# Splitting every group of a selective scan by pairs of states between TensorE and GpSimd, on eight Trainium2 cores

### What is the reference?

```python
def _mamba(x, win, wconv, bconv, wx, wdt, bdt, Alog, Dp, wout):
    u, z = jnp.split(x @ win.T, 2, axis=-1)
    ...                                     # u = silu(causal conv of 4 taps over time)
    dbc = u @ wx.T                          # dt (64 columns), Bm (16), Cm (16)
    delta = jax.nn.softplus(dt @ wdt.T + bdt)
    A = -jnp.exp(Alog)
    dA = jnp.exp(delta[..., None] * A)
    dBu = (delta * u)[..., None] * Bm[:, :, None, :]
    def step(h, t):
        dA_t, dBu_t, C_t = t
        h = dA_t * h + dBu_t
        return (h, jnp.einsum('bdn,bn->bd', h, C_t))
    ...                                     # y = sum over states, + u * Dp
    return (y * jax.nn.silu(z)) @ wout.T

s = concat([mamba_f(xn), flip(mamba_b(flip(xn)))]) @ wproj.T + bproj
g = silu(relu(xn @ Wq1.T + b1) @ Wq2.T + b2)
out = x + s * g                             # xn = layernorm(x)
```

### What does the change do?

Every group is now split in the same way. The first half (2 states) has its input from TensorE in PSUM (`times_b` of TensorE) and its decay in SBUF; the second has its input from GpSimd in SBUF (`times_b` of GpSimd) and its decay in PSUM. The product with C of the first half is GpSimd's (`times_c` there, now in every group), that of the second half VectorE's, 1024 columns instead of 2048. Decays and inputs that stand in SBUF are made three groups ahead of their scan. The copy of a group's last states for the next chunk is ScalarE's in all groups. The diagonal matrices of B come by DMA, from a zeroed scratch in HBM whose diagonals are written once a chunk (`store_dg`, `load_d`); ScalarE no longer builds them. `duT` has two buffers, and some semaphores and buffers are shared.

```diff
-        def diagB_sl(j):
-            return ring5(Bsl, j * NG)
+        def diagB_sl(j, g):
+            return ring5(Bsl, j * NG + g)[:, 0:1024]
+
+        def bcast_sl(j, g):
+            return ring5(Bsl, j * NG + g)[:, 1024:2048]
+
+        def dg_tile(g):
+
+            return dg_scr[g, 0:P * 1024].rearrange("(p c) -> p c", p=P)
+
+        def dg_diag(g, n):
+
+            return dg_scr[g].rearrange("(t c) -> t c", c=1025)[:, 0:1024] \
+                .rearrange("t (k m c) -> m k t c", k=4, m=2)[n, :, :, 0]
...
-            def b_of_group0(s, p_):
+            def times_b(G):
+                s, g = divmod(G, NG)
+                if s >= NSTEP:
+                    return
                 j, et = divmod(s, NET)
-                pi = 2 * s * NG + p_
-                o = (pi % 2) * 1024
                 cr = carried(s)
-                taken_out(pe, "duT", s)
+                if g == 0:
+                    taken_out(pe, "duT", s)
                 if et == 0:
                     if j == 0:
-                        pe.wait_ge(diagB0_done, 2)
+                        pe.wait_ge(diagB0_done, g + 1)
                     else:
-                        pe.wait_ge(diagB_done, 16 * j)
-                if pi >= 2:
-                    pe.wait_ge(scanned, pi - 1)
+                        pe.wait_ge(ld_D[g % 2], d_turn(j, g))
+                if G >= 1:
+                    pe.wait_ge(scanned, 2 * G - 1)
                 else:
-                    pe.wait_ge(free[2 * pi], uses[2 * pi])
-                    pe.wait_ge(free[2 * pi + 1], uses[2 * pi + 1])
-                if cr:
+                    pe.wait_ge(free[0], uses[0])
+                    pe.wait_ge(free[1], uses[1])
+                if cr and g == 0:
                     pe.wait_ge(acar_done, fix_no(s) + 1)
                 for k in range(4):
                     for n in range(2):
-                        i = 8 * p_ + 2 * k + n
-                        mm = pe.matmul(out=ps[:, o + n * TC + k * P:o + n * TC + (k + 1) * P],
-                                       lhsT=duT[:, k * P:(k + 1) * P],
-                                       rhs=diagB_sl(j)[:, i * P:(i + 1) * P],
+                        i = 2 * k + n
+                        mm = pe.matmul(out=ps[:, n * TC + k * P:n * TC + (k + 1) * P],
+                                       lhsT=ring(duT, s, 2)[:, k * P:(k + 1) * P],
+                                       rhs=diagB_sl(j, g)[:, i * P:(i + 1) * P],
                                        start=(k == 0), stop=(k == 3 and not cr))
                 if cr:
                     for n in range(2):
-                        t0 = o + n * TC + first(s)
+                        t0 = n * TC + first(s)
+                        a0 = GN * g + n
                         mm = pe.matmul(out=ps[:, t0:t0 + 1], lhsT=ident[:],
-                                       rhs=acar_sl(s)[:, 2 * p_ + n:2 * p_ + n + 1],
-                                       start=False, stop=True)
+                                       rhs=acar_sl(s)[:, a0:a0 + 1], start=False, stop=True)
                 mm.then_inc(b_product, 1)
...
-                    pe.wait_ge(c0_done, 2 * s + 2)
-                else:
-                    pe.wait_ge(c_done, c_no(G))
+                pe.wait_ge(pc_done, G + 1)
+                pe.wait_ge(c_done, G + 1)
...
-                b_of_group0(s, 1)
                 if s in (1, 2):
                     for i in range(4 * s + 4, 4 * s + 8):
                         turn_x(i, MB)
+                times_b(G0 + 1)
                 if s >= 1:
                     sum_states(G0 - 1)
-                if more:
-                    turn_du(s + 1, coming(s, 14))
                 units(s, 0)
                 if s + 2 < NSTEP:
                     delta_in(s + 2)
+                if more:
+                    turn_du(s + 1, None)
+                times_b(G0 + 2)
+                sum_states(G0)
+                total(s, "1")
+                units(s, 1)
                 for a, bk in zip(us, (MU, MB)):
                     project("u", a, bk)
                 if jd == 2 * NCH - 1:
                     dt_b_c(jd, MU)
-                total(s, "1")
                 if jd is not None and jd < 2 * NCH - 1:
                     dt_b_c(jd, MB)
-                units(s, 1)
+                times_b(G0 + 3)
+                sum_states(G0 + 1)
                 units(s, 2)
-                sum_states(G0)
                 total(s, "2")
-                sum_states(G0 + 1)
                 if more:
                     project("z", s + 1, MU)
                 for a, bk in zip(us, (MC, MB)):
                     convolve(a, bk)
                 total(s, "3")
-                if more:
-                    b_of_group0(s + 1, 0)
+                times_b(G0 + 4)
                 sum_states(G0 + 2)
                 units(s, 3)
                 total(s, "3b")
...
-            def diag_b(j, part):
-                q = j * NG
-                if part == 0:
-                    act.wait_ge(bT_done, j + 1)
-                    if q >= 5:
-                        act.wait_ge(b_done, b_no(((q - 5) // NG * NET + NET - 1) * NG + NG - 1, 1))
-                    else:
-                        complete(act, "u", 9)
-                for i in range(8 * part, 8 * part + 8):
-                    pr, r = divmod(i, 8)
-                    c = NS * (r // 2) + 2 * pr + r % 2
-                    act.activation(out=diagB_sl(j)[:, i * P:(i + 1) * P], in_=ident[:],
-                                   func=AF.Identity, scale=bT[:, c:c + 1]).then_inc(diagB_done, 1)
...
-            def decay(G, *ns):
+            def decay(G, p_):
                 s, g = divmod(G, NG)
+                if s >= NSTEP:
+                    return
                 j, et, fwd, c, half = info(s)
-                if g == 0 and ns[0] == 0:
+                if g == 0 and p_ == 0:
                     act.wait_ge(delta_done, s + 1)
                     act.wait_ge(far_set, s + 1)
-                    if G >= 4:
-                        act.wait_ge(y_summed, G - 3)
-                for n in ns:
-                    pi = 2 * G + n // 2
+                if p_ == 0 and G >= 4:
+                    act.wait_ge(y_summed, G - 3)
+                if p_ == 1 and G >= 1:
+                    act.wait_ge(scanned, 2 * G)
+                elif p_ == 1:
+                    act.wait_ge(free[2], uses[2])
+                    act.wait_ge(free[3], uses[3])
+                for n in (2 * p_, 2 * p_ + 1):
                     col = half * 256 + et * NS + g * GN + n
-                    if g == 0:
-                        dst = ring(hb_sl(G), n, GN)
-                    else:
-                        dst = bank(2 * (pi % 2) + n % 2)
-                        if n % 2 == 0:
-                            act.wait_ge(scanned, pi - 1)
-                    act.activation(out=dst, in_=ring(delta, s, 3), func=AF.Exp,
-                                   scale=A_sb[:, col:col + 1]).then_inc(exp_done, 1)
+                    act.activation(out=bank(n) if p_ else ring(hb_sl(G), n, GN),
+                                   in_=ring(delta, s, 3), func=AF.Exp,
+                                   scale=A_sb[:, col:col + 1]) \
+                        .then_inc(exp_ps if p_ else exp_hb, 1)
...
+                keep_carry(G0 - 1)
+                decay(G0, 1)
                 if s >= 1:
                     for a in u_tiles(s - 1):
                         silu_u(a)
                     silu_z(s)
                     evac(s, "silu")
                 evac(s, "0")
+                if s == 1:
+                    act.wait_ge(diagB0_done, NG)
                 if s in (1, 2):
                     rstd(s + 1)
                     for i in range(4 * s + 4, 4 * s + 8):
                         put_x(i)
-                decay(G0 + 1, 0, 1)
+                decay(G0 + 3, 0)
+                keep_carry(G0)
+                decay(G0 + 1, 1)
+                if s + 2 < NSTEP:
+                    delta_exp(s + 2)
                 if more:
-                    put_du(s + 1, newb)
-                keep_carry(G0)
-                decay(G0 + 1, 2, 3)
+                    put_du(s + 1, None)
                 evac(s, "1")
                 sweep(s, "1")
-                decay(G0 + 2, 0, 1)
-                if s + 2 < NSTEP:
-                    delta_exp(s + 2)
+                decay(G0 + 4, 0)
+                keep_carry(G0 + 1)
+                decay(G0 + 2, 1)
                 evac(s, "1b")
                 for a in us:
                     put_u(a)
                 if jd == 2 * NCH - 1:
                     put_dbc(jd)
-                keep_carry(G0 + 1)
-                decay(G0 + 2, 2, 3)
-                decay(G0 + 3, 0, 1)
-                evac(s, "2")
-                if oldb is not None:
-                    diag_b(oldb, 1)
-                sweep(s, "2")
                 if s + 2 < NSTEP:
                     delta_ln(s + 2)
                     if carried(s + 2):
                         carry_factor(s + 2)
```

(238 more changed lines are left out.)

105 lines of the change are left out of this document (47 added, 58 removed).

### Where does the old version spend its time?

The page is one execution under the profiler, slowest core; times in us unless marked ns, Lnnn a source line. Parts: engine busy times, 40 slices in busy tenths (PEclk is TensorE's granted clock), DMA queues, the critical chain, the costliest instruction groups (busy, mean ns, idle before and its releaser), DMA issues.

```text
span 3186.7 us, 48595 instructions; the slowest of 8 cores (3161.1 to 3186.7 us)
## 1 busy us (share of the span) xinstructions
PE 2384.1 (75%) x12100; PEld 1081.7 (34%) x12100; DVE 3010.0 (94%) x2003; ACT 2565.4 (81%) x4366; POOL 2383.9 (75%) x1745
## 2 busy tenths in 40 slices
PE   5566777777776677777878878787878878687786
PEld 2222332333332233233333333333333333333332
DVE  4699998999999999999999999999999999999997
ACT  3578998889998999978888888878897777766672
POOL 1478876777777888788887777787788887777773
PEclk9778998899987888789999999999999989898997
DMA  9568776655774545522242222322232243644434
GB/s 192 169 149 193 167 162 163 146 141 156 188 192 118 152 117 146 169 83 89 80 128 85 94 83 84 123 86 88 81 115 87 85 139 102 198 123 159 133 115 129
DMA packets 324302, 415.05 MB, mean 130 GB/s; under 512 B 75456, under 2 KB 249920, under 8 KB 312512
## 3 DMA queue, kind: packets, MB, share of 16 engines
q1 hardware_dynamic: 300288, 376.65, 39.5%
q0 software_dynamic: 22736, 34.90, 7.6%
q10 hardware_dynamic: 1008, 0.40, 0.1%
HBM read 378.35 MB, written 76.81 MB: 143 GB/s over the span
## 4 chain that ended last, share of the span: by engine, by line
DVE 32%; issue 24%; PE 21%; ACT 16%; DMA 4%; DVEq 1%; POOL 1%; SPq 1%; ACTq 0%; POOLq 0%
DVE hb L1318 21%; ACT ps L1105 6%; DVE hb L1337 6%; PE ps L791 4%; PE ps L817 4%; PE ps L669 4%; ACT hb L1105 2%; PE ps L843 2%; DMA wp_scr<-ev 2%; DVE yb L1344 1%; PE ps L752 1%; PE ps L806 1%; PE ps L952 1%; DMA win<-win_sl_f 1%; ACT arena L1152 1%
## 5 line engine op out<-in xcount | busy, mean ns | idle before, releaser
L1529 POOL TENSOR_TENSOR hb<-du,Bsl 128x1024 bf16<-128x1024 bf16 x768 | 1631.4, 2127 | 321.5 <-DVE hb L1337 231.0
L1318 DVE TENSOR_TENSOR_SCAN hb<-ps,hb 128x1024 bf16<-128x1024 f32 x768 | 1716.4, 2272 | 21.7 <-ACT ps L1105 20.9
L1105 ACT ACTIVATE ps<-delta,A_sb 128x512 f32<-128x512 bf16 x1536 | 990.2, 683 | 155.5 <-DVE hb L1318 151.9
L791 PE MATMUL ps<-hb,ident 128*128 128x512 bf16 x2048 | 584.6, 419 | 509.5 <-DVE hb L1337 474.6
L1318 DVE TENSOR_TENSOR_SCAN hb<-hb,ps 128x1024 bf16<-128x1024 bf16 x256 | 580.7, 2268 | 9.9 <-PE ps L752 6.8
L1543 POOL TENSOR_TENSOR hb<-hb,Csl 128x1024 bf16<-128x1024 bf16 x256 | 537.8, 2121 | 36.3 <-ACT hcar L1111 35.6
L1337 DVE TENSOR_TENSOR hb<-hb,Csl 128x2048 bf16<-128x2048 bf16 x384 | 515.0, 1341 | 51.4 <-ACT hcar L1111 33.2
L669 PE MATMUL ps<-xn,win 128*128 128x512 bf16 x1920 | 503.7, 410 | 20.9 <-ACT duT L1028 16.6
L791 PEld LDWEIGHTS ps<-hb,ident 128*128 128x128 bf16 x2048 | 186.9, 102 | 759.8 <-issue 616.8
L1105 ACT ACTIVATE hb<-delta,A_sb 128x512 bf16<-128x512 bf16 x512 | 331.1, 709 | 0.0
L817 PE MATMUL ps<-xn,slab 128*128 128x512 bf16 x1024 | 270.2, 411 | 33.9 <-ACT big L1125 33.9
(11 more groups left out here) (108 smaller groups left out, 2612.6 us busy)
## 6 DMA issues: line engine op xcount, KB each, us to landing
win<-winq SPq DMA_DIRECT2D x208, 256.0 KB, 2.8
arena<-w1t_sl SPq DMA_DIRECT2D x64, 512.0 KB, 6.6
slab<-w1q SPq DMA_DIRECT2D x32, 1024.0 KB, 4.9
arena<-w2t_sl SPq DMA_DIRECT2D x64, 512.0 KB, 5.8
slab<-w2q SPq DMA_DIRECT2D x32, 1024.0 KB, 5.2
slab<-wp_scr SPq DMA_DIRECT2D x24, 1024.0 KB, 5.1
Csl<-bc_scr SPq DMA_DIRECT2D x32, 512.0 KB, 9.1
y_scr<-yb SPq DMA_DIRECT2D x128, 128.0 KB, 2.9
```

What stands on the lines that cost most here:

```text
L791: mm = pe.matmul(out=bank(YB), lhsT=ident[:], rhs=ring(hb_sl(G), n, GN), start=False, stop=(g == NG - 1 and n == GN - 1))
L1105: act.activation(out=dst, in_=ring(delta, s, 3), func=AF.Exp, scale=A_sb[:, col:col + 1]).then_inc(exp_done, 1)
L1318: dve.tensor_tensor_scan(out=h, data0=d0, data1=d1, initial=0.0, op0=ALU.mult, op1=ALU.add).then_inc(scanned, 1)
L1529: pool.tensor_mul(out=hb_half(G, h_).rearrange("p (n t) -> p n t", n=2), in0=ring(du, s, 2).unsqueeze(1).broadcast_to([P, 2, TC]), in1=rin ...
```

### How long did it take before?

| | |
|---|---|
| median of 3 runs | 3181.79 us (3180.6 to 3188.59) |
| the profiled execution | 3188.27 us, span 3186.7 us on its slowest core |
| VectorE (DVE) busy | 3010.0 us, 94% |
| ScalarE (ACT) busy | 2565.4 us, 81% |
| TensorE (PE) busy | 2384.1 us, 75% |
| GpSimd (POOL) busy | 2383.9 us, 75% |
| chain that ended last, by engine | DVE 32%, issue 24%, PE 21%, ACT 16%, DMA 4% |

### Did it help?

Run time went up by 16.9%.

The kernel after the change took 3719.31 to 3722.72 us against 3180.6 to 3188.59 us before: a ratio of 1.1685, with a 95% interval of 1.1655 to 1.1716. It is slower by 17%, not by the 2% that was forecast.

What follows compares the result with a forecast made beforehand. VectorE set the pace at about 23.5 us a step; the change allowed it 22.3, but GpSimd's wait on sums (23.1) and TensorE's delay made about 24.1: 0.6 us more times 128, plus 3182, gives about 3255 us, range 3115 to 3340.

Steps and rivals of the forecast that it cites:

- the loop alone: Case where TensorE is never late at a sum: about 3130 us, 0.4 us a step less; faster had chance 0.24.
- TensorE's lateness: Between sums of groups 1 and 2 TensorE needs 5.6 us against GpSimd's 4.6 to 4.8: up to 1 us a step.
- The price of the half product: VectorE's product with C on half the columns: 671 to 750 ns each, saving 130 to 172 us.
- The loop: GpSimd's product with C, TensorE's sum, GpSimd's next input into that slot: 5.6 to 5.8 us a group, 23.1 us a step.

### Why "slower" came out right and its size was wrong

**The main cause of the 17%** is the order of GpSimd's work against VectorE's: VectorE's products run into GpSimd's. While a GpSimd product of 2.12 us runs, a VectorE product that reads both inputs from SBUF does not advance. In the kernel after the change VectorE's product with C took 1797 ns in the mean and 658 ns at least, and its row grew by 405 us of the 531 us by which the span grew. When GpSimd began its own product with C only after VectorE's of the same group, with its work two groups ahead of the scan instead of three, VectorE's took 723 ns, 370 us in all instead of 920 (that kernel still took 3526.39 us, as TensorE's sums then waited 640 us for GpSimd). The kernel before had kept the two apart by waits of GpSimd for VectorE's products, which the change took out. Taking these waits out of the kernel before, with one for VectorE's capped exponential, and nothing else, cost it 4% (3316.71 us). A second cause stands beside it, a loop through TensorE's sum: with VectorE's product left out altogether the changed kernel still took 3519.28 us. Both were countered when GpSimd and ScalarE made inputs and decays two groups ahead of their scan instead of three and GpSimd began its next product with B only after VectorE's product with C: with all its work kept, the changed kernel came from about 3720 to about 3290 us.

**The forecast was** that VectorE's product gets cheaper with half its columns, that GpSimd, TensorE's sum and GpSimd again form a loop of 5.6 to 5.8 us a group which eats the gain, and that TensorE comes late at the sums: about 3255 us in all. It took 3719.31 us. That it was slower at all came out right by luck: by the forecast's own terms the loop alone gave 3130 us, less than before, and only TensorE's lateness made it slower; that lateness did not show (3 below).

1. *The price of the half product failed.* It was put at 671 to 750 ns, from the 1341 ns of the whole one. That row was a price under the old order. The trace before had it in view, in GpSimd's idle times (the last column):

```profile
L1529 POOL TENSOR_TENSOR hb<-du,Bsl 128x1024 bf16<-128x1024 bf16 x768 | 1631.4, 2127 | 321.5 <-DVE hb L1337 231.0
...
L1516 POOL MEMSET delta<- 128x1 bf16 x128 | 12.9, 100 | 318.6 <-DVE du L1298 318.6
```

GpSimd stood idle for 231.0 us before its products with B until VectorE's product with C had ended, and for 318.6 us before a small memset until VectorE's product of delta and u, which follows a product with C, had. These read like slack of an engine off the path, but they kept GpSimd away from VectorE's products. The diff deletes the waits behind the first; the memset keeps its wait, which its data need, but is moved behind two of GpSimd's products. Only the first was tested by itself (the 4% above). In the new order 512 products cost 919.8 us instead of the 344 to 384 us forecast.

2. *The loop was right and too short.* One period in the trace after is 6.40 us: 2.42 us for the product with B and the carry, 2.12 us for the product with C, 0.55 us for VectorE's product that could only go on then, 1.02 us for the sum, and about 0.3 us of signals. The 0.55 us was missing, because VectorE's product had been taken as done by then. With VectorE's product left out the loop ran at 6.04 us a group from 1600 to 2400 us; but the kernel took 3519.28 us, more than 512 such periods (3092 us). ScalarE, too, had its early decays behind the sums, and the scans then waited 394 us for ScalarE.

3. *TensorE was not late.* It stood waiting 459 times for its 512 sums, 660.6 us in all, for VectorE's products (355 us) and GpSimd's (305 us). The excess of up to 1 us a step that the forecast saw there did not show.

4. *The two causes do not add up.* Without VectorE's product the time is 200 us less than after the change (3519.28 us); with the loop opened by working two groups ahead, about the same (3714.79 us); each alone holds the kernel over 3500 us. In the opened loop GpSimd begins its product with B right behind its product with C, and the waits of other operations grow: VectorE's product of delta and u went from 817 to 1599 ns. With the loop open and GpSimd's product with B held until VectorE's product was done, some 430 us came back.

The Trainium skill, page "SBUF — State Buffer", section "Who interferes with whom", says that a VectorE instruction with two inputs in SBUF contends with a GpSimd instruction that reads SBUF, and that the later one is blocked for the whole of the other and not slowed in part. The trace agrees: products with both inputs in SBUF ended 0.55 us after GpSimd's, and scans, with one input in PSUM, kept their 2.26 to 2.28 us beside GpSimd. By that rule a product that meets a GpSimd product is priced by when GpSimd ends, and the forecast should have asked where GpSimd is at that time.

What stays open: the last 3.5%. In the best order tried, VectorE's product still took 1296 ns, so some 293 us of waiting are left (512 x (1296 - 723)), more than the 110 us or so that are missing. But with the loop open and the product gone altogether the kernel took 3149.97 us, with the scans waiting 256 us for ScalarE's decays and TensorE's inputs, and with VectorE's product of delta and u still held up (1624 ns). So a price of the split itself is neither shown nor ruled out; whether the split, free of waits, would beat the kernel before was not tried. TensorE's clock was not tested either: the mean granted was 0.863 in the profile after and 0.896 before, and a matmul of the sums took 449 instead of 419 ns. At four matmuls a sum and one sum a group that is an estimated 61 us at most on the loop (512 x 4 x 30 ns); what lowered the clock stays open.

### What carries over to other kernels?

An idle time with a releaser on another engine can be a turn that somebody gave: before a change removes a wait that no data needs, look at what the other engine does in that time and whether both read SBUF. A product's mean in a row holds for the neighbours that it had: before the change its least and median (1191 and 1226 ns) lay close together because GpSimd was kept away, and they did not tell what half of it costs in another order. And with a ring of N slots, an engine that reads a slot and writes the slot N ahead in its very next instruction waits for everybody who uses that slot in between; one slot less of lead opens that loop, but alone it did not shorten the time here (3714.79 us).

### What did the runs show of the hardware beyond that?

A VectorE instruction that waits for GpSimd does not keep its place: with the changed kernel working two groups ahead, three products of GpSimd, with a DMA issue between the first two, passed a waiting VectorE product, which needs 0.66 us and took 7.69 us. It is not only products of two tensors: there a VectorE operation with a single tensor input in SBUF (the capped exponential, 128x512 bf16) took 1656 ns, against 284 ns in the kernel before. And the blocking goes both ways. In the kernel before, GpSimd's carry of two columns, which took 0.20 us a little later, took 1.18 us beside a VectorE product of 1.20 us:

```profile
2401.41 1.20 DVE L1337 TENSOR_TENSOR hb<-hb,Csl 128x2048 bf16<-128x2048 bf16 x1
2401.48 1.18 POOL L1563 TENSOR_TENSOR hb<-hb,acar 128x2 bf16<-128x2 bf16 x1
...
2405.07 0.20 POOL L1563 TENSOR_TENSOR hb<-hb,acar 128x2 bf16<-128x2 bf16 x1
```
